# Expert layers: TensorE one tile ahead, second sends three to a tile, early write-backs behind them

## The chip, the cores and the metric

The kernel runs on one core of one Trainium2 chip. Its time is the device time in microseconds (us) of that core; the time shown is the median of three runs. Next to it stands one profiled execution, whose trace gives every row below.

## The reference, cut to what matters

Two layers, each a graph convolution and then a mixture of eight experts of which each token uses two. The change touches the experts alone:

```python
h1 = jnp.einsum('nc,ehc->neh', flat, w1)          # layer 0: 8192 tokens of 128, hidden 341
h3 = jnp.einsum('nc,ehc->neh', flat, w3)
y = jnp.einsum('neh,ech->nec', jax.nn.silu(h1) * h3, w2)
out = jnp.einsum('ne,nec->nc', gates, y)          # two of eight gates are not zero
...
h = gelu(jnp.einsum('bsd,edf->bsef', x, W1p) + b1p)   # layer 1: hidden 512
priv = jnp.einsum('bsef,efd->bsed', h, W2p) + b2p
routed = jnp.einsum('bsed,bse->bsd', priv, mask)      # two of eight again
```

## The kernel before

Tokens are sorted by expert through memory. Each token's row (128 values, an id and a gate) is sent by an indirect DMA of GpSimd (POOL) to its place in a table `rows`: 64 first sends (first choices, 128 tokens each) during the stage before the experts, and 64 second sends (second choices) at the start of the expert stage. The table is then worked off in `NT` = 71 tiles of `TS` = 256 rows. Tiles 0 to 24 hold first choices alone; from tile `PURE` = 25 on a tile may hold second choices, so SyncE (SP) starts the load of tile 25 only when all 64 second sends have landed (`route_sent_second`).

One tile j goes through these steps, each engine in its own written order, tied by semaphores:

- SP (`experts_sp`) loads the 256 rows into one of 4 buffers `xin`; a buffer is free when tile j-4 is transposed, aimed and finished.
- TensorE (PE, `experts_pe`): `turn_in` transposes the rows into bank 6 (2 matmuls); `up` multiplies with the first weights; `down` multiplies the hidden values with the second weights. The order of a tile is: its own ups, down of chunk 0, `turn_in` of tile j+1, the other downs. Layer 0 has 3 chunks (12 up instructions and 12 down instructions in the trace), layer 1 has 4 chunks (8 and 16).
- VectorE (DVE, `experts_dve`): `weights` reads the tile's expert number into a register (`value_load`) and copies that expert's weights (1066 columns in layer 0; 1028, after 128 of a bias, in layer 1); `turned` writes the tile's goals, waits for the transpose and copies it out of bank 6; in layer 0 the products of silu and the gate half; `finish` scales the result into a ring `ysb` of 18 slots.
- ScalarE (ACT): silu or gelu of each chunk.
- POOL (`experts_pool`): 64 second sends, one line each, with `give_back(j)` behind every eighth; then the remaining `give_back`s. A `give_back` is the write-back of a tile to memory (`planes`), 2 indirect DMAs; its count `freed` opens a ring slot, so `finish(j)` can't run until `give_back(j-15)` is reached.

Write-backs must be through before `fetch_second` reads the planes; so what ends TensorE's last tile ends the stage, in both layers.

Of the kernel before, what the change touches and what calls it, by code (L numbers as in the profile page):

```python
# [8 lines left out]
ALU = mybir.AluOpType  # L9
# [3 lines left out]
N = 64  # L13
P = 128
# [721 lines left out]
E8 = 8  # L736
# [23 lines left out]
RING = 18  # L760
EACH = 8
ZERO = E8 * CAP * ROW // (P * BLOCKS)

# [615 lines left out]
def uses(slot, ways):  # L1379
# [3 lines left out]

FIRST_LAYER = dict(w=NT, t=NT, xt=NT, goal=NT, ys=NT, freed=NT - 3, up=3 * NT, hs=3 * NT, hh=3 * NT,
                   down=NT)
FIRST_LAYER.update({f"xin{i}": 16 * uses(i, 4) for i in range(4)})
FIRST_LAYER.update({f"back{i}": 32 * uses(i, 3) for i in range(3)})


def experts_sp(nc, sp, S, t, route, xs, planes):  # L1390
    layer = route.layer
    s = lambda n: S(f"tile_{n}")
    past = lambda name, n: FIRST_LAYER[name] * layer + n
    route.all_sent(sp)
    sp.wait_ge(S("route_first"), layer + 1)
    for j in range(NT):
        if route.split and j == PURE:
            sp.wait_ge(S("route_sent_second"), 16 * N * sum(SPLIT[:layer + 1]))
        at = sp.value_load(t["first"][j:j + 1, 0:1], min_val=0, max_val=E8 * CAP - TS)  # L1399
        if j >= 4:  # L1400
            sp.wait_ge(s("t"), past("t", j - 3))
            sp.wait_ge(s("goal"), past("goal", j - 3))
            sp.wait_ge(s("ys"), past("ys", j - 3))
        sp.dma_start(t["xin"][j % 4], xs[bass.ds(at, TS), :].rearrange("(p h) c -> p (h c)", h=2)
                     ).then_inc(s(f"xin{j % 4}"), 16)
        if EARLY <= j < EARLY + TILES:
            fetch_early(sp, S, t, planes, layer, j - EARLY)


def experts_pool(nc, pool, S, t, route, xs, planes):  # L1410
# [17 lines left out]
    if route.split:  # L1428
        pool.wait_ge(S("route_second"), sum(SPLIT[:layer + 1]))
        route.mark_second(pool)  # L1430
        for q in range(N):
            route.send(q, 1, xs).then_inc(S("route_sent_second"), 16)
            if q % EACH == EACH - 1:
                give_back(j)
                j += 1
    for j in range(j, NT):
        give_back(j)


def experts_dve(nc, dve, own, S, t, ps, route):  # L1440
    layer = route.layer
    s = lambda n: S(f"tile_{n}")
    past = lambda name, n: FIRST_LAYER[name] * layer + n
    V, W = nc.vector, t["W"]

    def weights(j):
# [42 lines left out]
    route.all_sent(dve)  # L1489
    weights(0)  # L1490
    turned(0)
    for j in range(NT):
        if j >= 1:
            finish(j - 1)
        if j + 1 < NT:
            weights(j + 1)
        if layer == 0:
            for c, (a, w) in enumerate(CH0):
                n = 3 * j + c
                dve.wait_ge(s("hs"), past("hs", n + 1))  # L1500
                if j >= 1:
                    dve.wait_ge(s("down"), past("down", j))
                V.tensor_tensor(t["hh"][c][0:w, :], t["hs"][c][0:w, :], ps[c][0:w, TS:2 * TS], ALU.mult).then_inc(s("hh"), 1)  # L1503
# [9 lines left out]
def experts_act(nc, act, S, t, ps, layer):  # L1513
    s = lambda n: S(f"tile_{n}")
    past = lambda name, n: FIRST_LAYER[name] * layer + n
    A = nc.scalar
    n_c = CHUNKS[layer]
    for j in range(NT):
        for c in range(n_c):
            n = n_c * j + c  # L1520
            act.wait_ge(s("up"), past("up", n + 1))
            if layer == 0:
                w = CH0[c][1]
                if j >= 1:
                    act.wait_ge(s("hh"), past("hh", n - 2))
                A.activation(t["hs"][c][0:w, :], ps[c][0:w, 0:TS], ACT.Silu).then_inc(s("hs"), 1)  # L1526
            else:
                if j >= 1:
                    act.wait_ge(s("down"), past("down", j))
                A.activation(t["hh"][c], ps[c][:, 0:TS], ACT.Gelu,  # L1530
                             bias=t["wst"][j % 2][:, 2 * CH1 * P + c:2 * CH1 * P + c + 1]).then_inc(s("hh"), 1)


def experts_pe(nc, pe, S, t, ps, layer):
# [5 lines left out]
    def turn_in(j):  # L1540

        pe.wait_ge(s(f"xin{j % 4}"), past(f"xin{j % 4}", 16 * (j // 4 + 1)))
        if j >= 1:
            pe.wait_ge(s("xt"), past("xt", j))
        for h in range(2):
            ins = T.transpose(ps[6][:, h * P:(h + 1) * P], t["xin"][j % 4][:, h * ROW:h * ROW + P], t["ident"])  # L1546
        ins.then_inc(s("t"), 1)

    def up(j, c):
        w, x = t["wst"][j % 2], t["xte"][j % 2]  # L1550
        if c == 0:
            pe.wait_ge(s("w"), past("w", j + 1))
            pe.wait_ge(s("xt"), past("xt", j + 1))
        if j >= 1:
            pe.wait_ge(s("hh"), past("hh", n_c * (j - 1) + c + 1))
        if layer == 0:
            a, n = CH0[c]
            T.matmul(ps[c][0:n, 0:TS], w[:, a:a + n], x, start=True, stop=True)  # L1558
            T.matmul(ps[c][0:n, TS:2 * TS], w[:, HID0 + a:HID0 + a + n], x, start=True, stop=True).then_inc(s("up"), 1)  # L1559
        else:  # L1560
            T.matmul(ps[c][:, 0:TS], w[:, c * P:(c + 1) * P], x, start=True, stop=True).then_inc(s("up"), 1)  # L1561

    def down(j, c):
        n = CH0[c][1] if layer == 0 else P
        at = 2 * HID0 if layer == 0 else CH1 * P
        pe.wait_ge(s("hh"), past("hh", n_c * j + c + 1))
        if c == 0 and j >= 2:
            pe.wait_ge(s("ys"), past("ys", j - 1))
        for h in range(2):
            ins = T.matmul(ps[4 + j % 2][:, h * P:(h + 1) * P], t["hh"][c][0:n, h * P:(h + 1) * P],  # L1570
                           t["wst"][j % 2][0:n, at + c * P:at + (c + 1) * P], start=(c == 0 and h == 0),
# [386 lines left out]
def build(nc, d, out, scratch):  # L1958

    with ExitStack() as ctx:  # L1960
# [60 lines left out]
        t["wst"] = [room(PAY, WST[1]) for _ in range(2)]  # L2021
        xin = [room(PAY, 2 * ROW) for _ in range(4)]
        t["xin"], t["xini"] = xin, [a.bitcast(I32) for a in xin]
        for name, n in dict(xte=2, hh=4, hs=3).items():
            t[name] = [room(PAY, TS) for _ in range(n)]
        t["ysb"] = [work[:, k * TS:(k + 1) * TS].rearrange("p (h c) -> p h c", h=2) for k in range(RING)]
# [45 lines left out]
        def _(sp):  # L2072
# [127 lines left out]
```

## Time and profile before

| | us |
|---|---|
| median of 3 runs (1365.45 to 1366.93) | 1365.65 |
| the profiled execution's own time | 1366.45 |
| its span, first to last instruction | 1364.7 |
| busy in the span: PE, PEld (weight load), DVE, ACT, POOL | 1078.4, 913.4, 907.4, 598.5, 626.8 |
| mean granted TensorE clock, share of full speed | 0.939 |

Starts are counted from the first instruction of the span. Matmuls are pipelined: a merged row's length reaches to the end of its last instruction, so the spacing of starts is the time that TensorE really spends.

### The profile page before, as it was taken

Reading aid. Unit: us, or ns where it says so; the run is one execution under the profiler, and the core shown is the slowest. Engines: PE = TensorE matmul, PEld = TensorE weight load, DVE = VectorE, ACT = ScalarE, POOL = GpSimd, SP = SyncE. Lnnn points to the kernel's source line nnn. Section 1 sums busy time; section 2 is a strip of 40 time slices with the busy share of each in tenths; the row PEclk is TensorE's granted clock in tenths of the full one; section 3 lists DMA queues with packets and bytes.
Section 4 is the critical chain, followed back from the end, with each engine's and each line's share of the span. In section 5 each row is a group of like instructions: output and inputs, shape, how many; then the busy total and the mean of one; then the engine's idle time right before and its main releaser. Section 6 shows DMA issues by size and latency. Waiting matters only on the chain. (4 is left out here: it accounts for less than half of the span.)

```text
span 1364.7 us, 23928 instructions
## 1 busy us (share of the span) xinstructions
PE 1078.4 (79%) x6500; PEld 913.4 (67%) x6500; DVE 907.4 (66%) x3700; ACT 598.5 (44%) x1665; POOL 626.8 (46%) x611
## 2 busy tenths in 40 slices
PE   4555578258871899899999487799989996999990
PEld 3555567246661788788888343377767995999990
DVE  5777679858775566566677685888744553555773
ACT  2556647315540222222222397477753442444440
POOL 2000000043556777777644700014445777777754
PEclk9999999999885899999999698799999998999995
DMA  9996000000111222222243610001011332223537
GB/s 212 429 427 255 2 1 1 0 0 7 38 37 47 79 79 79 77 83 78 88 115 105 220 45 0 16 9 35 32 35 55 87 86 71 87 86 95 142 94 246
DMA packets 59268, 125.57 MB, mean 92 GB/s; under 512 B 13132, under 2 KB 39637, under 8 KB 57600
## 3 DMA queue, kind: packets, MB, share of 16 engines
q0 software_dynamic: 20000, 73.21, 14.3%
q1 hardware_dynamic: 39136, 50.84, 13.9%
q8 instruction: 53, 0.87, 0.3%
q14 instruction: 79, 0.65, 0.2%
HBM read 50.83 MB, written 74.99 MB: 92 GB/s over the span
## 5 line engine op out<-in xcount | busy, mean ns | idle before, releaser
L1423 POOL DMA_INDIRECT planes<-work,goal x284 | 297.6, 1048 | 137.9 <-DVE work L1482 62.0
L1010 POOL DMA_INDIRECT rows<-pay,slot x256 | 262.7, 1026 | 205.9 <-issue 71.2
L1570 PE MATMUL bank<-pay 128*128 128x128 f32 (+1 forms) x1988 | 275.4, 279 | 0.0
L1570 PEld LDWEIGHTS bank<-pay 128*128 128x128 f32 (+1 forms) x1988 | 262.8, 193 | 10.5 <-DVE pay L1503 0.4
L1530 ACT ACTIVATE pay<-bank,pay 128x256 f32<-128x256 f32 x284 | 125.8, 474 | 157.6 <-PE bank L1561 157.6
L1526 ACT ACTIVATE pay<-bank 128x256 f32<-128x256 f32 (+1 forms) x213 | 81.4, 382 | 252.7 <-PE bank L1559 218.1
L1561 PE MATMUL bank<-pay 128*128 128x256 f32 x568 | 136.1, 383 | 1.5 <-DVE pay L1465 1.5
L1558 PE MATMUL bank<-pay 128*128 128x256 f32 (+1 forms) x426 | 128.9, 384 | 0.6 <-DVE pay L1465 0.6
L1559 PE MATMUL bank<-pay 128*128 128x256 f32 (+1 forms) x426 | 128.5, 384 | 0.0
L1503 DVE TENSOR_TENSOR pay<-pay,bank 128x256 f32<-128x256 f32 (+1 forms) x213 | 88.8, 417 | 57.6 <-ACT pay L1526 56.4
L1455 DVE COPY pay<-wreg 128x1066 f32 (+1 forms) x142 | 104.1, 733 | 34.3 <-issue 34.3
L195 PE MATMUL bank<-u 63*64 63x2 f32 (+61 forms) x496 | 73.7, 255 | 67.3 <-DVE u L180 66.2
L195 PEld LDWEIGHTS bank<-u 63*64 63x64 f32 (+61 forms) x496 | 64.4, 217 | 72.7 <-DVE u L180 71.4
L1561 PEld LDWEIGHTS bank<-pay 128*128 128x128 f32 x568 | 103.7, 193 | 13.0 <-DVE pay L1455 1.7
L1559 PEld LDWEIGHTS bank<-pay 128*128 128x128 f32 (+1 forms) x426 | 76.7, 180 | 16.9 <-issue 0.3
L1546 PE MATMUL bank<-consts,pay 128*128 128x128 f32 x284 | 55.0, 276 | 32.2 <-DMA pay<-rows 31.3
L1558 PEld LDWEIGHTS bank<-pay 128*128 128x128 f32 (+1 forms) x426 | 71.5, 181 | 11.3 <-issue 1.1
L1784 PE MATMUL bank<-wreg,work 128*128 128x128 f32 x512 | 70.1, 284 | 11.0 <-ACT work L1843 11.0
L1784 PEld LDWEIGHTS bank<-wreg,work 128*128 128x128 f32 x512 | 63.9, 195 | 21.2 <-ACT work L1843 15.7
L714 POOL MEMSET work<- 128x868 f32 x1 | 0.8, 821 | 166.8 <-DVE u L350 166.8
L1465 DVE COPY pay<-bank 128x256 f32<-128x256 f32 x142 | 59.5, 419 | 14.2 <-PE bank L1546 14.2
L1477 DVE TENSOR_TENSOR pay<-bank,pay 128x256 f32<-128x256 f32 x71 | 30.1, 425 | 58.0 <-PE bank L1570 58.0
(409 smaller groups left out, 2019.4 us busy)
## 6 DMA issues: line engine op xcount, KB each, us to landing
rows<-pay POOLq DMA_DIRECT2D x10, 3432.0 KB, 56.1
pay<-rows SPq DMA_DIRECT2D x142, 130.0 KB
u<-planes SPq DMA_DIRECT2D x64, 256.0 KB, 3.5
planes<-work,goal POOLq DMA_INDIRECT x284
wreg<-in_w SPq DMA_DIRECT2D x1, 4264.0 KB, 24.8
wreg<-in_w SPq DMA_DIRECT2D x1, 4112.0 KB, 13.0
X<-in_x SPq DMA_DIRECT2D x2, 2048.0 KB, 20.3
rows<-pay,slot POOLq DMA_INDIRECT x256, 2.3
```

The costliest lines, as they stand in the source:

```text
L195: T.matmul(out, A[0:rows, col:col + 1].to_broadcast([rows, N]), rhs, start=True, stop=True).then_inc(hp, 1)
L1010: return self.nc.gpsimd.indirect_dma_start(out=xs, out_offset=bass.IndirectOffsetOnAxis(ap=self.t["slot"][:, k, q:q + 1], axis=0), in_=sel ...
L1423: nc.gpsimd.indirect_dma_start(out=planes, out_offset=bass.IndirectOffsetOnAxis(ap=t["goal"][:, j * 2 + h:j * 2 + h + 1], axis=0), in_=t[" ...
L1455: V.tensor_copy(t["wst"][j % 2][:, 0:WB[layer]], W[:, bass.ds(expert * WB[layer], WB[layer])]).then_inc(s("w"), 1)
L1503: V.tensor_tensor(t["hh"][c][0:w, :], t["hs"][c][0:w, :], ps[c][0:w, TS:2 * TS], ALU.mult).then_inc(s("hh"), 1)
L1526: A.activation(t["hs"][c][0:w, :], ps[c][0:w, 0:TS], ACT.Silu).then_inc(s("hs"), 1)
L1530: A.activation(t["hh"][c], ps[c][:, 0:TS], ACT.Gelu, bias=t["wst"][j % 2][:, 2 * CH1 * P + c:2 * CH1 * P + c + 1]).then_inc(s("hh"), 1)
L1558: T.matmul(ps[c][0:n, 0:TS], w[:, a:a + n], x, start=True, stop=True)
L1559: T.matmul(ps[c][0:n, TS:2 * TS], w[:, HID0 + a:HID0 + a + n], x, start=True, stop=True).then_inc(s("up"), 1)
L1561: T.matmul(ps[c][:, 0:TS], w[:, c * P:(c + 1) * P], x, start=True, stop=True).then_inc(s("up"), 1)
L1570: ins = T.matmul(ps[4 + j % 2][:, h * P:(h + 1) * P], t["hh"][c][0:n, h * P:(h + 1) * P], t["wst"][j % 2][0:n, at + c * P:at + (c + 1) * P ...
L1784: ins = T.matmul(ps[4 + 2 * (i % 2)][:, q * P:(q + 1) * P], t["sh"][c][:, q * P:(q + 1) * P], t["WS"][:, (CH1 + c) * P:(CH1 + c + 1) * P], ...
```

## The change

POOL sends the second rows in groups of `SENDS` = 3; group k waits until tile k's transpose has been copied out (`tile_xt`). The first 12 groups (`BEHIND`) carry no write-back; each later group is followed by one; after the last send, write-backs follow two per tile copied out. TensorE does the ups of tile j+1 and `turn_in` of tile j+2 ahead of the downs of tile j. For that the hidden values and up banks are doubled, `xin` has 6 buffers, the layer-0 down result has one bank (7) in place of two, and VectorE's weight copy is split in two (`weights_up` for tile j+2, `weights_down` for tile j+1), each with its own `value_load`.

The core of the diff:

```diff
+XINS = 6
-EACH = 8
+SENDS = 3
+BEHIND = 12
...
# experts_sp
-        if j >= 4:
-            sp.wait_ge(s("t"), past("t", j - 3))
+        if j >= XINS:
+            sp.wait_ge(s("t"), past("t", j - XINS + 1))
...
# experts_pool
-        for q in range(N):
-            route.send(q, 1, xs).then_inc(S("route_sent_second"), 16)
-            if q % EACH == EACH - 1:
+        for k in range(-(-N // SENDS)):
+            pool.wait_ge(s("xt"), past("xt", k + 1))
+            for q in range(k * SENDS, min(N, (k + 1) * SENDS)):
+                route.send(q, 1, xs).then_inc(S("route_sent_second"), 16)
+            if k >= BEHIND:
                 give_back(j)
                 j += 1
+        while j < k:
+            k += 1
+            pool.wait_ge(s("xt"), past("xt", min(k + 1, NT)))
+            give_back(j)
+            give_back(j + 1)
+            j += 2
     for j in range(j, NT):
         give_back(j)
...
# experts_dve
     for j in range(NT):
         if j >= 1:
             finish(j - 1)
         if j + 1 < NT:
-            weights(j + 1)
-        if layer == 0:
-            for c, (a, w) in enumerate(CH0):
...
-        if j + 1 < NT:
-            turned(j + 1)
+            weights_down(j + 1)
+        if layer == 0 and j + 1 < NT:
+            product(j + 1, 0)
+        if j + 2 < NT:
+            weights_up(j + 2)
+        if layer == 0 and j + 1 < NT:
+            product(j + 1, 1)
+        if j + 2 < NT:
+            aims(j + 2)
+        if layer == 0 and j + 1 < NT:
+            product(j + 1, 2)
+        if j + 2 < NT:
+            turned(j + 2)
...
# experts_pe
     turn_in(0)
+    for c in range(n_c):
+        up(0, c)
+    turn_in(1)
     for j in range(NT):
+        if j + 1 < NT:
+            for c in range(n_c):
+                up(j + 1, c)
+        if j + 2 < NT:
+            turn_in(j + 2)
         for c in range(n_c):
-            up(j, c)
-        down(j, 0)
-        if j + 1 < NT:
-            turn_in(j + 1)
-        for c in range(1, n_c):
             down(j, c)
```

POOL at the start of layer 0's expert stage. Before, L1003 and L1005 mark the second rows, L1010 is a send and L1423 a write-back; the names in brackets are the semaphores waited for:

```order
L1005 COPY pay<-work 128x64
L1010 DMA rows<-pay,slot 67584x130 [waits route_marked]
L1010 DMA rows<-pay,slot 67584x130 x7
L1423 DMA planes<-work,goal 16384x128 [waits tile_ys,tile_goal]
L1423 DMA planes<-work,goal 16384x128
L1010 DMA rows<-pay,slot 67584x130 x8
L1423 DMA planes<-work,goal 16384x128 [waits tile_ys,tile_goal]
L1423 DMA planes<-work,goal 16384x128
```

The same place in the change, from its eleventh group on (L1014 is a send, L1427 a write-back):

```order
L1014 DMA rows<-pay,slot 67584x130 [waits tile_xt]
L1014 DMA rows<-pay,slot 67584x130 x2
L1014 DMA rows<-pay,slot 67584x130 [waits tile_xt]
L1014 DMA rows<-pay,slot 67584x130 x2
L1014 DMA rows<-pay,slot 67584x130 [waits tile_xt]
L1014 DMA rows<-pay,slot 67584x130 x2
L1427 DMA planes<-work,goal 16384x128 [waits tile_ys,tile_goal]
L1427 DMA planes<-work,goal 16384x128
L1014 DMA rows<-pay,slot 67584x130 [waits tile_xt]
L1014 DMA rows<-pay,slot 67584x130 x2
```

The first write-back moved from behind 8 sends to behind 39, and from there on one stands behind every third send, where before one stood behind every eighth.

TensorE in a tile of layer 0 before (L1558 and L1559 are ups, L1570 downs, L1546 the transposes of the next tile):

```order
L1558 MATMUL bank<-pay 128x256 [waits tile_hh,tile_xt,tile_w]
L1559 MATMUL bank<-pay 128x256
L1558 MATMUL bank<-pay 128x256 [waits tile_hh]
L1559 MATMUL bank<-pay 128x256
L1558 MATMUL bank<-pay 85x256 [waits tile_hh]
L1559 MATMUL bank<-pay 85x256
L1570 MATMUL bank<-pay 128x128 [waits tile_ys,tile_hh]
L1570 MATMUL bank<-pay 128x128
L1546 MATMUL bank<-consts,pay 128x128 [waits tile_xt,tile_xin3]
L1546 MATMUL bank<-consts,pay 128x128
L1570 MATMUL bank<-pay 128x128 [waits tile_hh]
L1570 MATMUL bank<-pay 128x128
```

And in the change: ups of tile 2 (L1615, L1616), transposes of tile 3 (L1603), downs of tile 1 (L1635):

```order
L1615 MATMUL bank<-pay 128x256 [waits tile_hh,tile_xt,tile_w_up]
L1616 MATMUL bank<-pay 128x256
L1615 MATMUL bank<-pay 128x256 [waits tile_hh]
L1616 MATMUL bank<-pay 128x256
L1615 MATMUL bank<-pay 85x256 [waits tile_hh]
L1616 MATMUL bank<-pay 85x256
L1603 MATMUL bank<-consts,pay 128x128 [waits tile_xt,tile_xin3]
L1603 MATMUL bank<-consts,pay 128x128
L1635 MATMUL bank<-pay 128x128 [waits tile_hh,tile_ys,tile_w_down]
L1635 MATMUL bank<-pay 128x128
```

The transposes moved ahead of all the downs, and those downs belong to the tile before, so the transposes of tile 25 stand ahead of the downs of tiles 23 and 24.

VectorE in one tile of layer 0 in the change, behind the first of its two register loads (L1475 is the second; L1491 and L1480 are the two copies, L1512 the products, L1497 the goals, L1505 the copy out of bank 6, L1529 `finish` of the next round):

```order
L1491 ISA [waits tile_down]
L1491 COPY pay<-wreg 128x384
L1512 TENSOR_TENSOR pay<-pay,bank 128x256 [waits tile_hs]
L1475 TENSOR_LOAD ints
L1475 ISA x2
L1480 ISA [waits tile_up]
L1480 COPY pay<-wreg 128x682
L1512 TENSOR_TENSOR pay<-pay,bank 128x256 [waits tile_hs]
L1497 COPY_PREDICATED goal<-real,pay 128x2 [waits tile_xin4]
L1512 TENSOR_TENSOR pay<-pay,bank 85x256 [waits tile_hs]
L1505 COPY pay<-bank 128x256 [waits tile_up,tile_t]
L1529 TENSOR_TENSOR work<-bank,pay 128x256 [waits tile_down]
```

Before, there was one register load and one copy of 1066 columns, all three products came behind it, and the goals stood between the last product and the copy out of bank 6.

## Rows read from the trace of the kernel before

**Rows 1.** Head of the page.

```profile
span 1364.7 us, 23928 instructions
```

**Rows 2.** Waits of TensorE, first expert stage: total us, times, longest.

```profile
PE bank L1546 <- DMA pay<-rows: 3.6, 1, 3.6
```

**Rows 3.** Waits of TensorE, second expert stage.

```profile
PE bank L1546 <- DMA pay<-rows: 12.5, 1, 12.5
```

**Rows 4.** Chain that ended last, around the second stage's tile 25: start, us, what.

```profile
1149.20 2.29 DMA rows<-pay,slot
1152.62 2.02 DMA pay<-rows
```

**Rows 5.** Timeline, first stage: the last second send, and tile 25 (start, us, engine).

```profile
554.52 1.36 POOL L1010 DMA_INDIRECT rows<-pay,slot  x1 [0.30 <-issue]
...
560.16 0.48 PE L1546 MATMUL bank<-consts,pay 128*128 128x128 f32 x2 [3.61 <-DMA pay<-rows]
```

**Rows 6.** Timeline, second stage: tile 25.

```profile
1154.69 0.69 PE L1546 MATMUL bank<-consts,pay 128*128 128x128 f32 x2 [12.45 <-DMA pay<-rows]
```

**Rows 7.** Windows: length, PE, PEld, DVE, ACT, POOL busy (x instructions), PEclk, DMA share, GB/s.

```profile
460.26:556.17 95.91, 95.91 (x590) 85.35 (x589) 61.62 (x158) 26.00 (x69) 75.17 (x68) 1.00 0.28 76
562.59:665.55 102.96, 102.96 (x630) 91.63 (x629) 66.26 (x169) 27.61 (x73) 79.79 (x76) 0.99 0.27 80
1055.99:1141.50 85.51, 85.51 (x598) 80.79 (x598) 50.59 (x138) 40.39 (x93) 66.29 (x63) 1.00 0.29 82
1141.50:1150.47 8.97, 0.73 (x6) 0.52 (x4) 0.73 (x2) 0.80 (x2) 6.84 (x7) 0.84 0.16 52
```

**Rows 8.** Timeline, the first tiles of the first stage.

```profile
448.67 0.42 DVE L1465 COPY pay<-bank 128x256 f32<-128x256 f32 x1 [0.58 <-PE bank L1546]
...
455.56 0.41 DVE L1465 COPY pay<-bank 128x256 f32<-128x256 f32 x1
...
456.37 0.42 DVE L1482 TENSOR_TENSOR work<-bank,pay 128x256 f32<-128x256 f32 x1 [0.40 <-PE bank L1570]
...
457.65 1.04 POOL L1423 DMA_INDIRECT planes<-work,goal  x1 [2.25 <-DVE work L1482]
```

**Rows 9.** Timeline, the first tiles of the second stage.

```profile
1048.08 0.41 DVE L1465 COPY pay<-bank 128x256 f32<-128x256 f32 x1
...
1048.63 3.60 PE L1561 MATMUL bank<-pay 128*128 128x256 f32 x8 [1.45 <-DVE pay L1465]
...
1056.00 1.25 POOL L1423 DMA_INDIRECT planes<-work,goal  x1 [7.07 <-DVE work L1482]
```

**Rows 10.** Timeline, one tile in the middle of the first stage.

```profile
601.01 0.60 PE L1558 MATMUL bank<-pay 128*128 128x256 f32 x2
601.21 0.43 DVE L1482 TENSOR_TENSOR work<-bank,pay 128x256 f32<-128x256 f32 x1 [0.40 <-PE bank L1570]
...
601.97 0.72 DVE L1455 COPY pay<-wreg 128x1066 f32 x1 [0.33 <-issue]
...
603.80 0.38 ACT L1526 ACTIVATE pay<-bank 85x256 f32<-85x256 f32 x1 [0.48 <-DVE pay L1503]
...
604.62 0.41 DVE L1465 COPY pay<-bank 128x256 f32<-128x256 f32 x1
...
605.24 0.60 PE L1558 MATMUL bank<-pay 128*128 128x256 f32 x2
```

**Rows 11.** Timeline, one tile in the middle of the second stage.

```profile
1200.97 0.38 PE L1546 MATMUL bank<-consts,pay 128*128 128x128 f32 x2
...
1201.19 1.50 PE L1570 MATMUL bank<-pay 128*128 128x128 f32 x12
...
1202.53 1.89 PE L1561 MATMUL bank<-pay 128*128 128x256 f32 x8
...
1204.02 0.23 DVE L1454 COPY pay<-pay 128x128 f32 x1 [0.41 <-issue]
...
1204.26 0.61 PE L1570 MATMUL bank<-pay 128*128 128x128 f32 x4
```

More of the change, by code:

```diff
@@ L1381, in uses @@
     return len(range(slot, NT, ways))
[L1384 removed]
+FIRST_LAYER = dict(w_up=NT, w_down=NT, t=NT, xt=NT, goal=NT, ys=NT, freed=NT - 3, up=3 * NT, hs=3 * NT, hh=3 * NT,
                    down=NT)
[L1386 removed]
+FIRST_LAYER.update({f"xin{i}": 16 * uses(i, XINS) for i in range(XINS)})
 FIRST_LAYER.update({f"back{i}": 32 * uses(i, 3) for i in range(3)})
@@ L1443, in experts_dve, with weights_up, weights_down @@
     past = lambda name, n: FIRST_LAYER[name] * layer + n
-    V, W = nc.vector, t["W"]
-    def weights(j):
+    V, W, lo, all_w = nc.vector, t["W"], WU[layer], WB[layer]
+    def weights_up(j):
+        expert = dve.value_load(t["expert"][j:j + 1, 0:1], min_val=0, max_val=E8 - 1)
+        if j >= 2:
+            dve.wait_ge(s("up"), past("up", UPS[layer] * (j - 1)))
+            if layer == 1:
+                dve.wait_ge(s("hh"), past("hh", CH1 * (j - 1)))
+        V.tensor_copy(t["wst"][j % 2][:, 0:lo], W[:, bass.ds(expert * all_w, lo)]).then_inc(s("w_up"), 1)
+    def weights_down(j):
         expert = dve.value_load(t["expert"][j:j + 1, 0:1], min_val=0, max_val=E8 - 1)
@@ L1489, in experts_dve @@
     route.all_sent(dve)
-    weights(0)
+    weights_up(0)
+    weights_down(0)
+    weights_up(1)
+    aims(0)
     turned(0)
+    aims(1)
+    if layer == 0:
+        for c in range(3):
+            product(0, c)
+    turned(1)
     for j in range(NT):
@@ L1516, in experts_act @@
     A = nc.scalar
-    n_c = CHUNKS[layer]
     for j in range(NT):
-        for c in range(n_c):
-            n = n_c * j + c
-            act.wait_ge(s("up"), past("up", n + 1))
+        for c in range(CHUNKS[layer]):
+            act.wait_ge(s("up"), past("up", up_done(layer, j, c)))
+            if j >= 2:
+                act.wait_ge(s("down"), past("down", j - 1))
+            y, h = ps[up_bank(layer, j, c)], t["hid_e"][j % 2][c]
             if layer == 0:
                 w = CH0[c][1]
-                if j >= 1:
-                    act.wait_ge(s("hh"), past("hh", n - 2))
-                A.activation(t["hs"][c][0:w, :], ps[c][0:w, 0:TS], ACT.Silu).then_inc(s("hs"), 1)
-            else:
[L1528 to L1531, printed above, removed]
+                A.activation(h[0:w, :], y[0:w, 0:TS], ACT.Silu).then_inc(s("hs"), 1)
+            else:
+                if c == 0:
+                    act.wait_ge(s("w_up"), past("w_up", j + 1))
+                A.activation(h, y[:, (c % 2) * TS:(c % 2 + 1) * TS], ACT.Gelu,
+                             bias=t["wst"][j % 2][:, CH1 * P + c:CH1 * P + c + 1]).then_inc(s("hh"), 1)
 def experts_pe(nc, pe, S, t, ps, layer):
@@ L1563, in down @@
+            T.matmul(y[0:n, TS:2 * TS], w[:, HID0 + a:HID0 + a + n], x, start=True, stop=True).then_inc(s("up"), 1)
+        else:
+            if j >= 2 and c % 2 == 0:
+                pe.wait_ge(s("hh"), past("hh", n_c * (j - 2) + c + 2))
+            ins = T.matmul(y[:, (c % 2) * TS:(c % 2 + 1) * TS], w[:, c * P:(c + 1) * P], x, start=True, stop=True)
+            if c % 2 == 1:
+                ins.then_inc(s("up"), 1)
     def down(j, c):
         n = CH0[c][1] if layer == 0 else P
-        at = 2 * HID0 if layer == 0 else CH1 * P
+        at = WU[layer]
@@ L1566, in down @@
+        if c == 0:
+            pe.wait_ge(s("w_down"), past("w_down", j + 1))
+            if layer == 0 and j >= 1:
+                pe.wait_ge(s("ys"), past("ys", j))
+            if layer == 1 and j >= 2:
+                pe.wait_ge(s("ys"), past("ys", j - 1))
         pe.wait_ge(s("hh"), past("hh", n_c * j + c + 1))
-        if c == 0 and j >= 2:
-            pe.wait_ge(s("ys"), past("ys", j - 1))
         for h in range(2):
-            ins = T.matmul(ps[4 + j % 2][:, h * P:(h + 1) * P], t["hh"][c][0:n, h * P:(h + 1) * P],
+            ins = T.matmul(ps[down_bank(layer, j)][:, h * P:(h + 1) * P], t["hid_e"][j % 2][c][0:n, h * P:(h + 1) * P],
@@ L2021, in build @@
         t["wst"] = [room(PAY, WST[1]) for _ in range(2)]
-        xin = [room(PAY, 2 * ROW) for _ in range(4)]
+        xin = [room(PAY, 2 * ROW) for _ in range(XINS)]
         t["xin"], t["xini"] = xin, [a.bitcast(I32) for a in xin]
-        for name, n in dict(xte=2, hh=4, hs=3).items():
-            t[name] = [room(PAY, TS) for _ in range(n)]
+        t["xte"] = [room(PAY, TS) for _ in range(2)]
+        t["hid_e"] = [[room(PAY, TS) for _ in range(CH1)] for _ in range(2)]
         t["ysb"] = [work[:, k * TS:(k + 1) * TS].rearrange("p (h c) -> p h c", h=2) for k in range(RING)]
```

65 lines of the change are left out of this document (37 added, 28 removed).

## The prediction

> **What bounds the kernel now.** The head of the page gives the span that all starts below belong to [rows 1]. The change is in the two expert stages, so I asked first what TensorE waits for in each. The list of its waits has one long entry per stage: a single wait for a load of table rows, 3.6 us in the first [rows 2] and 12.5 us in the second [rows 3]. The chain that ended last says which load: in the second stage it passes from a send of rows (1149.20) to a load (1152.62) and on to TensorE [rows 4]. That is tile 25, the first that needs the second sends. The timeline shows the same in the first stage: the last second send starts at 554.52, tile 25 is transposed at 560.16, 5.64 us later [rows 5]; in the second stage 1149.20 to 1154.69, 5.49 us [rows 4, 6]. So up to tile 25 POOL sets the end, and a faster TensorE only waits longer there. Behind tile 25 TensorE is busy without a break to the end of the stage.
>
> How fast is POOL? The windows give length over count, from one DMA's start to that of the next one behind the window: 95.91/68 = 1.410 us beside running tiles in the first stage, 102.96/76 = 1.355 later in it, 85.51/63 = 1.357 in the second, and 8.97/7 = 1.281 in the stretch where TensorE and VectorE stand still [rows 7]. The second of these windows holds write-backs alone, the fourth mostly sends: kind matters little, neighbours matter. POOL has no slack before the last send, except two pauses before the first write-back, 2.25 us [rows 8] and 7.07 us [rows 9]. I count its queue, therefore.
>
> **The queue ahead of the last send.** Before, 64 sends and 7 write-backs of 2 DMAs: the last send is the 78th DMA. In the change groups 12 to 20 carry a write-back each, 9 in all, ahead of the last send: it is the 82nd. Besides, the queue starts later, since the first group waits for tile 0 and the second for tile 1.
>
> *First stage.* Tile 1 is copied out at 455.56 + 0.41 = 455.97; from such an end to the POOL DMA that waited for it now take 457.65 - 456.79 = 0.86 us [rows 8]. So group 1 starts at 456.8, and at one group a tile (4.17 us, below) group 12 starts 11 tiles later, at 502.7. Its 3 sends (3.8 to 4.2 us) just fit a tile. From there POOL is alone the limit: to the last send there are 27 more sends and 18 write-back DMAs, 45 intervals. Until TensorE runs out of tiles at about 555 I take 1.38 us (between 1.355 and 1.410): 38 intervals; then 7 at 1.281. The last send starts at 564.1, and with 5.5 us behind it tile 25 comes at 569.6: **+9.4 us**. Bounds: all intervals at 1.281 from 502.5 give 560.1 (+5.5); 1.410 to 555.6 from 503.4 give 565.8 (+11.1).
>
> *Second stage.* VectorE now does three register loads ahead of the first copy out of bank 6, where there was one; a load costs 0.41 us of idle time there [rows 11], so with the extra copy some 1.2 us: tile 0 is out at 1049.7 instead of 1048.49. The first ups spread over 3.4 us (their row of 3.60 less the overlap of its end [rows 9], where a later tile's is 1.89 [rows 11]); with transposes (0.22), latency and copy tile 1 is out at 1054.1, and group 1 starts at 1055.0. A tile takes 3.73 us, three sends 3.84 or more, so POOL is the limit at once: 60 sends and 18 write-back DMAs, 78 intervals. At 1.357 to about 1129, then 1.31 (VectorE copies less there, next paragraph): 1159.8, tile 25 at 1165.3: **+10.6 us**. Bounds: 1.281 throughout 1154.9 (+5.7), 1.357 throughout 1160.8 (+11.6).
>
> *The ring.* `finish(j)` waits for `give_back(j-15)`, which comes later now. In the second stage write-back 4 is behind 59 DMAs, at 1055 + 56 x 1.357 = 1131, where `finish(19)` would run at 1129; from there VectorE, then TensorE, advance with POOL (5 DMAs, 6.7 us a tile). By tile 25 that is overtaken: write-back 9 starts 1.3 us after the last send, ahead of tile 25, and later ones come every 2.7 us against 3.73 us a tile. So the ring stall is swallowed by the wait for tile 25 and costs nothing of its own; without that wait it would be some 8 us.
>
> **What TensorE has left when tile 25 arrives.** Before, it had 8 of 12 down instructions of tile 24 left in the first stage, 12 of 16 in the second. Now the transposes of tile 25 stand ahead of the downs of tiles 23 and 24: 24 and 32. A down costs (1202.53 - 1201.19)/12 = 0.112 us [rows 11]: **+1.8** and **+2.2 us**. TensorE idles for longer, with ready operands behind the waiting transpose.
>
> *Pace behind tile 25.* From [rows 11] an up is 1.73/8 = 0.216, the transposes 0.22. Layer 1: 8 x 0.216 + 16 x 0.112 + 0.22 = 3.74, which is the measured 3.73: full already, no gain. Layer 0: 12 x 0.216 + 12 x 0.112 + 0.22 = 4.15 against 605.24 - 601.01 = 4.23 [rows 10]: 0.08 us a tile, where the last down waits for the last product. The change removes that wait, since those products are then a tile old. What is late next is the copy out of bank 6: ScalarE starts the last silu 2.79 us after the tile's first up, ends at 3.17; product and goals now cost 0.40 up to the copy, and copy to next up takes 0.62: 4.19 as it stands, about 4.12 with the goals moved ahead of the product. Other VectorE work (finish, two loads of 0.33, copies of 0.26 and 0.46 by columns, two products) ends near 3.1, just ahead of that product, with POOL's interference on top. I take 4.17 and 46 tiles x 0.06 = **-2.8 us**, between -3.7 and 0. In layer 1 the VectorE chain is about 3.5 of 3.73 us; I take no loss.
>
> The six row buffers, the single down bank and the split weights only serve this; SP's loads are far ahead except at tile 25. Write-backs catch up before the end: behind the last send stand 124 DMAs, 124 x 1.41 = 175 and 124 x 1.357 = 168 us, while TensorE has 5.5 us to tile 25 and then 46 tiles left, 46 x 4.17 = 192 and 46 x 3.73 = 172 us.
>
> **Sum.** First stage 9.4 + 1.8 - 2.8 = +8.4; second 10.6 + 2.2 = +12.8; together +21.2 on the profiled execution's own 1366.45 us: 1387.6. That execution lies 0.8 us above the median of the runs, so I predict **1387 us**, 1.6% slower.
>
> **A rule on POOL's interval.** The last send of [rows 5] lasted 1.36 us and was issued while VectorE's weight copy ran; it is one of these hold-ups a tile that make 1.410 out of 1.281. The change makes two copies of one. The Trainium skill, page "SBUF — State Buffer", section "SBUF: two separate sides", says that a VectorE copy of this kind locks GpSimd out of a shared port pair, so that descriptors of a GpSimd-issued DMA can't be written until it ends. The rows agree in direction. By that rule the hold-up goes with the number and length of the copies, which speaks against the change; what it would do here is the second rival.
>
> **Rivals.**
> 1. *POOL runs undisturbed.* If VectorE's shorter copies fall between POOL's DMAs, all intervals are 1.281: (5.5 - 1.0) + (5.7 + 2.2) = +12.4, 1378 us. For it: VectorE stalls on the ring and leaves POOL alone. Against: every stretch with running tiles shows 1.355 or more. Chance 0.15.
> 2. *Two hold-ups a tile.* Each copy holds POOL up as the one copy does now, 3 x (1.410 - 1.281) = 0.39 us more a tile in the first stage (12.5 tiles, +4.9) and 2.75 x 0.076 = 0.21 in the second (some 20 tiles, +4.2): 1396 us. Here also falls VectorE missing 4.15 us. Against: the copies together move the same columns. Chance 0.17.
> 3. *Faster.* With r the interval, the sum is (45 r - 52.0 - 1.0) + (78 r - 94.2 + 2.2) = 123 r - 145: below zero only if r is under 1.18 us, if fewer changes between sends and write-backs let POOL issue quicker. At 1.10 it gives 1356 us. Nothing supports it: the smallest interval in the windows is 1.281, with nothing beside it. Chance 0.05.
> 4. *Nothing to see:* something else than the last send hides the delay at tile 25. The waits name only that load; chance 0.04.
>
> **How the numbers follow.** The forecast (1382 to 1392) has 0.59. The range 1376 to 1396 takes in rival 1 and most of rival 2. A measurement of this kernel can tell about 0.2% (2.7 us) from no change; by the cases slower has 0.90, the same 0.04, faster 0.06.
>
> **What the changed profile would show.** The waits of TensorE for the load at tile 25: about 15 us in the first stage, some 20 or more in the second, part of it perhaps as waits on VectorE before. The last second send at 564 and 1160 on the old time axis (the second plus 8 us); POOL's first send behind the first copy out of bank 6; 4.15 to 4.2 us a tile in the first stage and 3.73 in the second behind tile 25. I am wrong if the last send isn't later, if its delay isn't handed to TensorE's end, or if VectorE's longer list becomes the bound (over 4.25 or 3.8 us a tile).

## The result, and the profile after

| | before | after |
|---|---|---|
| median of 8 runs, us | 1365.83 (1361.71 to 1366.93) | 1392.16 (1387.45 to 1394.49) |
| profiled execution: own time, span, us | 1366.45, 1364.7 | 1394.72, 1392.9 |
| granted clock, mean of the execution | 0.939 | 0.926 |

The ratio is 1.0191, interval 1.0174 to 1.0209: 26.3 us slower by the medians, where 21.2 were forecast.

All of the forecast's stage sums start at the first transposes, so each stage is measured from there to the start of VectorE's last product out of a down bank. The timeline of after in the first stage (the first tile, POOL's first two groups, the last second send, tile 25, the end; it answers to [rows 5, 8]):

```profile
451.99 0.69 PE L1603 MATMUL bank<-consts,pay 128*128 128x128 f32 x2 [15.52 <-DMA pay<-rows]
...
454.01 0.99 POOL L1014 DMA_INDIRECT rows<-pay,slot  x1 [5.43 <-DVE pay L1505]
...
459.74 0.98 POOL L1014 DMA_INDIRECT rows<-pay,slot  x1 [2.16 <-DVE pay L1505]
...
566.33 0.98 POOL L1014 DMA_INDIRECT rows<-pay,slot  x1 [0.30 <-issue]
...
571.74 0.69 PE L1603 MATMUL bank<-consts,pay 128*128 128x128 f32 x2 [14.27 <-DMA pay<-rows]
...
769.30 0.42 DVE L1529 TENSOR_TENSOR work<-bank,pay 128x256 f32<-128x256 f32 x1 [1.11 <-PE bank L1635]
```

The rows show the chain of the forecast: POOL waits for each tile's copied-out rows (5.43, 2.16), its last second send comes 114.3 us behind the first transposes (before: 106.6), tile 25 follows 5.4 us later, and TensorE has by then stood for 14.27 us. The same in the second stage (it answers to [rows 6, 9]), with one finish and one write-back of which more below:

```profile
1058.99 0.44 PE L1603 MATMUL bank<-consts,pay 128*128 128x128 f32 x2 [0.85 <-DVE X L1947]
...
1062.67 0.99 POOL L1014 DMA_INDIRECT rows<-pay,slot  x1 [12.33 <-DVE pay L1505]
...
1067.39 1.05 POOL L1014 DMA_INDIRECT rows<-pay,slot  x1 [1.16 <-DVE pay L1505]
...
1072.18 0.98 POOL L1014 DMA_INDIRECT rows<-pay,slot  x1 [1.18 <-DVE pay L1505]
...
1076.73 0.98 POOL L1014 DMA_INDIRECT rows<-pay,slot  x1 [0.88 <-DVE pay L1505]
...
1155.57 0.43 DVE L1529 TENSOR_TENSOR work<-pay 128x256 f32<-128x256 f32 x1
...
1162.40 0.98 POOL L1427 DMA_INDIRECT planes<-work,goal  x1 [0.30 <-issue]
...
1171.37 0.98 POOL L1014 DMA_INDIRECT rows<-pay,slot  x1 [0.30 <-issue]
...
1177.22 0.69 PE L1603 MATMUL bank<-consts,pay 128*128 128x128 f32 x2 [20.41 <-DMA pay<-rows]
...
1357.40 0.42 DVE L1524 TENSOR_TENSOR pay<-bank,pay 128x256 f32<-128x256 f32 x1 [0.30 <-issue]
```

From starts alone, us:

| | before | after | more | forecast |
|---|---|---|---|---|
| first stage: first transposes to tile 25 | 112.2 | 119.7 | +7.5 | +9.4 |
| tile 25 to the end | 197.4 | 197.6 | +0.2 | -1.0 |
| second stage: first transposes to tile 25 | 108.0 | 118.2 | +10.3 | +10.6 |
| tile 25 to the end | 174.7 | 180.2 | +5.5 | +2.2 |

The two stages take 7.7 and 15.8 us more, 23.5 together. The profiled executions differ by 28.3 us. The other 4.8 lie in stages that the change doesn't touch: the first transposes alone come 4.0 us later (447.95, 451.99). One stretch of such a stage, as windows (columns as in [rows 7]), first of before and then of after:

```profile
300.00:350.00 50.00, 42.03 (x244) 32.75 (x243) 38.69 (x167) 23.29 (x44) 22.42 (x20) 0.93 0.03 10
```

```profile
300.00:350.00 50.00, 41.56 (x213) 32.08 (x212) 36.46 (x156) 22.39 (x42) 20.04 (x18) 0.84 0.03 9
```

This stretch is the same in both kernels. It got a granted clock of 0.93 in one execution and 0.84 in the other, and did less in 50 us (244 TensorE instructions, 213). Over all profiles below, the time outside the two stages lies between 765 and 777 us (before 772, after 777). So the table that follows gives the stages beside the medians.

### The profile page after: what moved, and what is told of

The parts are those of the page before. It is cut to its first block and busy times, and to the rows that moved or that the text cites. A ratio compares the mean times of both kernels' runs of the same rounds, so it can differ in the third digit from the quotient of the medians.

```text
span 1392.9 us, 24517 instructions
## 1 busy us (share of the span) xinstructions
PE 1084.4 (78%) x6500; PEld 909.0 (65%) x6500; DVE 929.5 (67%) x3842; ACT 592.6 (43%) x1665; POOL 611.6 (44%) x611
## 3 DMA queue, kind: packets, MB, share of 16 engines
q1 hardware_dynamic: 39136, 50.84, 13.7%
## 5 line engine op out<-in xcount | busy, mean ns | idle before, releaser
L1014 POOL DMA_INDIRECT rows<-pay,slot x256 | 256.0, 1000 | 233.6 <-issue 69.9
L1427 POOL DMA_INDIRECT planes<-work,goal x284 | 289.0, 1018 | 154.7 <-DVE work L1529 81.8
L1635 PE MATMUL bank<-pay 128*128 128x128 f32 (+1 forms) x1988 | 247.7, 277 | 0.6 <-issue 0.6
L1635 PEld LDWEIGHTS bank<-pay 128*128 128x128 f32 (+1 forms) x1988 | 236.0, 194 | 0.9 <-issue 0.7
L1587 ACT ACTIVATE pay<-bank,pay 128x256 f32<-128x256 f32 x284 | 119.3, 471 | 178.5 <-PE bank L1620 176.9
L1620 PE MATMUL bank<-pay 128*128 128x256 f32 x568 | 139.4, 389 | 3.5 <-DVE pay L1505 3.1
L1615 PE MATMUL bank<-pay 128*128 128x256 f32 (+1 forms) x426 | 129.0, 385 | 1.7 <-DVE pay L1505 1.7
L1616 PE MATMUL bank<-pay 128*128 128x256 f32 (+1 forms) x426 | 127.6, 381 | 0.0
L1480 DVE COPY pay<-wreg 128x682 f32 (+1 forms) x142 | 74.4, 524 | 63.4 <-ACT pay L1587 26.3
L1512 DVE TENSOR_TENSOR pay<-pay,bank 128x256 f32<-128x256 f32 (+1 forms) x213 | 88.6, 416 | 19.6 <-ACT pay L1583 14.6
L1603 PE MATMUL bank<-consts,pay 128*128 128x128 f32 x284 | 55.7, 279 | 51.1 <-DMA pay<-rows 50.2
L1616 PEld LDWEIGHTS bank<-pay 128*128 128x128 f32 (+1 forms) x426 | 76.5, 180 | 16.7
L1603 PEld LDWEIGHTS bank<-consts,pay 128*128 128x128 f32 x284 | 40.4, 144 | 69.0 <-DMA pay<-rows 51.2
L1615 PEld LDWEIGHTS bank<-pay 128*128 128x128 f32 (+1 forms) x426 | 71.2, 180 | 12.9 <-issue 2.3
L1852 PEld LDWEIGHTS bank<-wreg,work 128*128 128x128 f32 x512 | 64.0, 196 | 21.2 <-ACT work L1911 15.7
L1491 DVE COPY pay<-wreg 128x384 f32 (+1 forms) x142 | 59.5, 419 | 23.3 <-issue 23.0
## 6 DMA issues: line engine op xcount, KB each, us to landing
X<-in_x SPq DMA_DIRECT2D x2, 2048.0 KB, 20.2
```

Source lines behind the costliest of these rows:

```text
L1014: return self.nc.gpsimd.indirect_dma_start(out=xs, out_offset=bass.IndirectOffsetOnAxis(ap=self.t["slot"][:, k, q:q + 1], axis=0), in_=sel ...
L1427: nc.gpsimd.indirect_dma_start(out=planes, out_offset=bass.IndirectOffsetOnAxis(ap=t["goal"][:, j * 2 + h:j * 2 + h + 1], axis=0), in_=t[" ...
L1512: V.tensor_tensor(h, h, ps[up_bank(0, j, c)][0:w, TS:2 * TS], ALU.mult).then_inc(s("hh"), 1)
L1587: A.activation(h, y[:, (c % 2) * TS:(c % 2 + 1) * TS], ACT.Gelu, bias=t["wst"][j % 2][:, CH1 * P + c:CH1 * P + c + 1]).then_inc(s("hh"), 1)
L1615: T.matmul(y[0:n, 0:TS], w[:, a:a + n], x, start=True, stop=True)
L1616: T.matmul(y[0:n, TS:2 * TS], w[:, HID0 + a:HID0 + a + n], x, start=True, stop=True).then_inc(s("up"), 1)
```

## The experiments

Measured, for all kernels together: the median, the ratio to the kernel before from runs on the same chip, the two expert stages, the wait of TensorE for rows at tile 25, and where the last second send starts behind the first transposes (each pair: first, second stage; us).

| kernel | median (runs) | ratio, 95% | stages | wait | last send |
|---|---|---|---|---|---|
| before | 1365.83 (8) | | 309.6, 282.6 | 3.6, 12.5 | 106.6, 102.5 |
| after | 1392.16 (8) | 1.0191 [1.0174, 1.0209] | 317.3, 298.4 | 14.3, 20.4 | 114.3, 112.4 |
| e1_old_queue | 1373.81 (4) | 1.0101 [1.0062, 1.0140] | 310.3, 290.1 | 7.7, 13.7 | 107.8, 103.8 |
| e2_new_queue_alone | 1382.94 (4) | 1.0158 [1.0130, 1.0186] | 320.2, 292.7 | 13.9, 21.5 | 116.3, 111.3 |
| e3_no_gate | 1368.14 (10) | 1.0044 [1.0023, 1.0064] | 311.2, 285.1 | 6.5, 8.6 | 107.6, 98.5 |
| e4_behind17 | 1363.70 (10) | 1.0000 [0.9978, 1.0022] | 305.3, 285.0 | none | 102.2, 99.2 |
| e5_no_gate_behind17 | 1350.17 (6) | 0.9911 [0.9881, 0.9941] | 301.9, 274.2 | none | 93.8, 85.3 |
| e6_old_order_no_gate_behind17 | 1346.87 (5) | 0.9874 [0.9845, 0.9904] | 304.1, 273.3 | none | 95.6, 88.0 |
| e7_no_adds | 1390.66 (5) | 1.0199 [1.0166, 1.0231] | 317.0, 294.0 | 14.2, 20.2 | 114.2, 110.2 |
| e8_all_sends_first | 1362.62 (10) | 0.9978 [0.9962, 0.9994] | 310.2, 277.6 | none | 84.2, 77.0 |

### The queue and the order, one at a time

The theory is that POOL's queue makes the loss; the rival is that the new order on TensorE and VectorE makes it. e1_old_queue is the changed kernel with the loop of before on POOL:

```diff
-        for k in range(-(-N // SENDS)):
-            pool.wait_ge(s("xt"), past("xt", k + 1))
-            for q in range(k * SENDS, min(N, (k + 1) * SENDS)):
-                route.send(q, 1, xs).then_inc(S("route_sent_second"), 16)
-            if k >= BEHIND:
+        for q in range(N):
+            route.send(q, 1, xs).then_inc(S("route_sent_second"), 16)
+            if q % EACH == EACH - 1:
                 give_back(j)
                 j += 1
-        while j < k:
-            k += 1
-            pool.wait_ge(s("xt"), past("xt", min(k + 1, NT)))
-            give_back(j)
-            give_back(j + 1)
-            j += 2
```

> The changed kernel with POOL's old queue: no wait for copied-out tiles, a write-back behind every eighth second send. Queue theory (the last second send's place in POOL's queue sets tile 25): the last send is again the 78th DMA and starts early; only the pause before the first write-back is some 2.5 to 3 us longer, since tile 0 is finished a tile's ups later. First stage +1.5, second stage about +8.5 (pause, later start, 20 more downs behind tile 25, slower last tiles), so about 1376 us. Rival (TensorE's order and VectorE's longer list cost the time): stays near 1390 us.

e2_new_queue_alone puts the removed lines of this diff, with SENDS = 3 and BEHIND = 12, into the kernel before.

> The kernel before with the new POOL queue alone (groups of three behind copied-out tiles, write-backs from the thirteenth group on). Queue theory: the last send some 10 us later in each stage, so about 1386 us, with TensorE's waits at tile 25 near 14 and 23 us. Rival (TensorE's order and VectorE's list): within 2 us of the kernel before, 1366 us.

TensorE's waits for rows at tile 25, of e1 and then of e2 (line, total us, times, longest; first stage, then second):

```profile
PE bank L1596 <- DMA pay<-rows: 7.7, 1, 7.7
...
PE bank L1596 <- DMA pay<-rows: 13.7, 1, 13.7
```

```profile
PE bank L1555 <- DMA pay<-rows: 13.9, 1, 13.9
...
PE bank L1555 <- DMA pay<-rows: 21.5, 1, 21.5
```

The long waits go with the queue, whichever order the other engines have. By the stages, the new queue alone costs 20.7 us and the new order alone 8.2, of 23.5 for both; 7.5 of the order's 8.2 are in the second stage, where e1's last send starts 1.3 us later than before and the rest falls behind it. So the queue is most of the loss, and the order, by itself, costs something too. The interval of e1's ratio reaches from 8.5 to 19 us over before, so its size stands on the profile.

### What in the queue costs

Two things delay the last send: the waits for a tile's rows to be copied out (the gates), and the nine write-backs ahead of it. e3_no_gate takes the gates away:

```diff
-            pool.wait_ge(s("xt"), past("xt", k + 1))
...
-            pool.wait_ge(s("xt"), past("xt", min(k + 1, NT)))
```

> The changed kernel without the waits for copied-out tiles in POOL's queue; the order of sends and write-backs is unchanged. Queue theory: sends start before tile 0 again, the last is still the 82nd DMA: about 5 us earlier in the first stage, 12 us in the second, so about 1375 us. Rival (the waits cost nothing, since three sends fit a tile): 1392 us, no change.

e4_behind17 keeps them and lets the write-backs begin five groups later, four of them ahead of the last send:

```diff
-BEHIND = 12
+BEHIND = 17
```

> The changed kernel with write-backs starting five groups later (18th group instead of 13th), gates kept: 4 write-backs instead of 9 ahead of the last send, 10 DMAs fewer. Queue theory: 11 us less in the first stage, 13 us less in the second, about 1368 us. Rival (held-back write-backs block VectorE's finish through the ring of 18 slots): the stall moves to tiles 18 to 22 and the time stays above 1380 us.

e5_no_gate_behind17 makes both edits.

> The changed kernel with both: no waits for copied-out tiles, and write-backs from the 18th group on. Queue theory: the last send is the 72nd DMA and starts early, so tile 25's rows land about when TensorE gets there; the waits of 15 and 20 us go, with the slow-clock stretch and the blocked downs behind them: about 1349 us. Rival (another wait takes their place, finish on the ring or rows that land late): 1360 us or more.

Without gates the waits shrink to these (e3):

```profile
PE bank L1601 <- DMA pay<-rows: 6.5, 1, 6.5
...
PE bank L1601 <- DMA pay<-rows: 8.6, 1, 8.6
```

and with fewer write-backs ahead the wait for rows is gone from both stages. The longest ones that are left in the second stage, of e4 and of e5:

```profile
PE bank L1620 <- DVE pay L1480: 5.2, 4, 3.3
```

```profile
PE bank L1618 <- issue: 0.2, 1, 0.2
```

What e4 shows there is the ring: VectorE's products into it wait for POOL five times in that stage, 10.6 us in all, and TensorE's waits for the weights come behind them.

By the stages, taking the gates away gives 19.4 us, five write-backs fewer give 25.4, both together 39.6. The medians, not all from one chip, say some 24, 28 and 42. e5 is faster than the kernel before, with the changed kernel's order: the loss was in the queue's numbers and waits, not in the idea to send first.

### The order, without the queue's delay

e6_old_order_no_gate_behind17 is the kernel before with the queue of e5:

```diff
+SENDS = 3
+BEHIND = 17
...
-        for q in range(N):
-            route.send(q, 1, xs).then_inc(S("route_sent_second"), 16)
-            if q % EACH == EACH - 1:
+        for k in range(-(-N // SENDS)):
+            for q in range(k * SENDS, min(N, (k + 1) * SENDS)):
+                route.send(q, 1, xs).then_inc(S("route_sent_second"), 16)
+            if k >= BEHIND:
                 give_back(j)
                 j += 1
+        while j < k:
+            k += 1
+            give_back(j)
+            give_back(j + 1)
+            j += 2
```

> The kernel before with that queue alone (groups of three, no waits, write-backs from the 18th group on), TensorE and VectorE as before. Queue theory: its waits of 3.6 and 12.5 us go with their slow-clock stretches of some 1.5 us each: about 1347 us, and the same within 4 us as the run with TensorE one tile ahead, whose 0.08 us a tile in the first stage stands against slower last tiles in the second. Rival (TensorE one tile ahead is what lets TensorE run through): 1355 us or more.

Its longest wait in the second stage is this one, behind a wait of VectorE for a ring slot of 3.9 us:

```profile
PE bank L1568 <- DVE pay L1462: 3.0, 1, 3.0
```

Both intervals lie below 1 (0.9881 to 0.9941 and 0.9845 to 0.9904), and they overlap. e6 is the fastest kernel of this study, and faster than the kernel before and the changed one. With the same queue, TensorE a tile ahead is 2.2 us shorter in the first stage (301.9, 304.1) and 0.9 longer in the second (274.2, 273.3), one profile each: no net gain that the medians show.

### The late tiles of the second stage

The forecast took no loss there. In after, from about tile 59 on, a tile takes more than the 3.73 us of before:

```profile
1310.51 0.38 PE L1603 MATMUL bank<-consts,pay 128*128 128x128 f32 x2
...
1312.44 0.68 DVE L1686 TENSOR_TENSOR X<-X,u 128x512 f32<-128x512 f32 x1
1313.04 0.41 DVE L1524 TENSOR_TENSOR pay<-bank,pay 128x256 f32<-128x256 f32 x1
1313.48 0.43 DVE L1529 TENSOR_TENSOR work<-pay 128x256 f32<-128x256 f32 x1
...
1314.42 0.38 PE L1603 MATMUL bank<-consts,pay 128*128 128x128 f32 x2
...
1315.45 0.68 DVE L1480 COPY pay<-wreg 128x516 f32 x1 [0.42 <-ACT pay L1587]
1316.12 0.41 DVE L1505 COPY pay<-bank 128x256 f32<-128x256 f32 x1
1316.46 0.67 DVE L1686 TENSOR_TENSOR X<-X,u 128x512 f32<-128x512 f32 x1
...
1318.43 0.38 PE L1603 MATMUL bank<-consts,pay 128*128 128x128 f32 x2
```

The tiles are 3.91 and 4.01 us apart, and the products of finish (L1524, L1529) come right behind the add of a plane (L1686) with no idle time noted: VectorE is late, not TensorE. To test it, e7_no_adds leaves the early adds of the first plane in the second layer out, so its output lacks them; their wait and their count stay:

```diff
-            add_plane(V, dve, S, t, layer, j - EARLY - 1, "early", 4)
+            if layer == 1:
+                T = j - EARLY - 1
+                dve.wait_ge(S(f"early{T % 4}"), 16 * (TILES // 4 * layer + T // 4 + 1))
+                V.nop().then_inc(S("early_add"), 1)
+            else:
+                add_plane(V, dve, S, t, layer, j - EARLY - 1, "early", 4)
```

> The changed kernel without the second layer's adds of the first plane (16 adds of 0.68 us on VectorE between tiles 55 and 70; the output lacks them). Theory: the slow last tiles of the second stage (3.9 to 4.1 us) are VectorE's longer list plus these adds; without them 3.73 us a tile and 2.7 us less, about 1389.5 us. Rival (POOL's write-backs or the fetches of planes slow them): the tiles stay at 3.9 to 4.1 us and the time at 1392 us.

Two late tiles of e7, and a product of finish between them:

```profile
1297.14 0.38 PE L1608 MATMUL bank<-consts,pay 128*128 128x128 f32 x2
...
1299.34 0.42 DVE L1524 TENSOR_TENSOR pay<-bank,pay 128x256 f32<-128x256 f32 x1 [0.47 <-PE bank L1640]
...
1300.87 0.38 PE L1608 MATMUL bank<-consts,pay 128*128 128x128 f32 x2
```

They are 3.73 us apart again, and finish waits for TensorE (0.47). The mean of the last 13 tiles is 3.76 us in e7 and 3.93 in after; it is 3.92 to 3.94 in e1, e3, e4 and e5 too, and 3.73 in before, e2, e6 and e8. From tile 25 to the end e7 takes 178.2 us instead of 180.2. The adds are therefore off the path in the order of before, and on it in the changed kernel's longer list: about 2.0 us. Whether the list's length or its order decides that, no run separates. The medians can't show that: the intervals of e7 and after overlap.

### What the ring waits for

By the forecast the second stage had to stall from tile 19 on, and the profile of after shows no such stall. e8_all_sends_first is e6 with BEHIND = 22, so that nothing but the ring can hold the tiles.

```diff
-BEHIND = 17
+BEHIND = 22
```

> The kernel before with all 64 second sends first and without waits for tiles, every write-back behind them (TensorE and VectorE as before). It asks how the ring of 18 slots holds VectorE. Reading A, as in the prediction: finish of tile j runs only once POOL executes the write-back of tile j-15; then finish of tile 18 waits until about 98 us after the first stage's start instead of 88, and likewise in the second: some 23 us more than with write-backs from the 18th group, about 1370 us. Reading B: it needs only tile j-18's write-back landed, since POOL's counts run ahead of its DMAs: stalls of some 4 and 8 us at tile 18, about 1359 us. In both no wait for rows at tile 25.

Around the second stage's tile 18 in e8 (the finish of tile 17, the two DMAs of write-back 0, the finish of tile 18, the second DMAs of write-backs 1 and 2, the first DMA of write-back 3):

```profile
1119.86 0.42 DVE L1489 TENSOR_TENSOR work<-pay 128x256 f32<-128x256 f32 x1
...
1126.74 0.98 POOL L1424 DMA_INDIRECT planes<-work,goal  x1 [0.30 <-issue]
1128.03 0.98 POOL L1424 DMA_INDIRECT planes<-work,goal  x1 [0.31 <-issue]
...
1130.40 0.43 DVE L1489 TENSOR_TENSOR work<-pay 128x256 f32<-128x256 f32 x1 [6.84 <-POOLq L1421]
...
1130.59 1.09 POOL L1424 DMA_INDIRECT planes<-work,goal  x1 [0.30 <-issue]
...
1133.41 0.98 POOL L1424 DMA_INDIRECT planes<-work,goal  x1 [0.30 <-issue]
1134.70 1.43 POOL L1424 DMA_INDIRECT planes<-work,goal  x1 [0.30 <-DMA planes<-work,goal]
```

The finish of tile 18 runs 2.37 us behind the start of write-back 0's second DMA, and 4.30 us ahead of write-back 3's. By the forecast's reading it would have had to come behind write-back 3. The rows decide for the second theory, that a finish waits until the tile 18 places earlier has landed. So does the pace: behind one gap of 12.06 us between the transposes of tiles 20 and 21 the next tiles come after 4.58 and 3.73 us, not every 6.7. The time does not decide between the two: 1362.62 lies between the 1370 and the 1359 that they gave. e8's last second send is the earliest of all, and it is slower than e6 by 6.1 us in the first stage and 4.3 in the second: the ring now sets the end.

## Why the prediction held, and where its steps missed

**The mechanism.** It said that the last second send, put back from the 78th to the 82nd DMA of POOL's queue behind a later start, hands its delay to tile 25 and to the end of the stage. That is what after shows, and e2 shows it with the queue alone; e3, e4 and e5 take the delay away in parts. The forecast of 1387 us is 5 us short of 1392. Of the stages' 2.3 us too little, its terms missed by -1.9, +1.2, -0.3 and +3.3, so part of the closeness is luck.

**The first stage's delay: 7.5 instead of 9.4 us.** Windows of after, from group 12 to the send of the last second group, then its part beside running tiles and its part in the wait, as in [rows 7]:

```profile
505.41:567.61 62.20, 52.06 (x323) 45.25 (x321) 36.38 (x101) 14.93 (x39) 48.17 (x46) 0.96 0.23 69
505.41:555.76 50.35, 50.35 (x316) 44.24 (x315) 34.82 (x98) 13.78 (x36) 39.06 (x37) 1.00 0.25 74
562.48:567.61 5.13, 0.00 (x0) 0.00 (x0) 0.00 (x0) 0.00 (x0) 3.91 (x4) 0.50 0.15 52
```

Group 12 starts 53.4 us behind the first transposes, where 54.7 were forecast: group 1 starts 7.75 us behind them (459.74 - 451.99) and not 8.85, and the 11 tiles from there came every 4.15 us and not every 4.17. The 45 intervals then took 60.9 us (566.33 - 505.42), 1.353 each, where 61.4 were forecast. Beside tiles the interval is 50.35/37 = 1.361, alone 5.13/4 = 1.283. This makes 1.3 + 0.5 of the 1.9 us.

**The pace of the first stage held.** Two tiles of after (it answers to [rows 10]):

```profile
600.32 0.60 PE L1615 MATMUL bank<-pay 128*128 128x256 f32 x2
...
603.86 0.41 DVE L1505 COPY pay<-bank 128x256 f32<-128x256 f32 x1
...
604.47 0.60 PE L1615 MATMUL bank<-pay 128*128 128x256 f32 x2
```

This tile takes 4.15 us instead of 4.23, the mean behind tile 25 is 4.17. The copy out of the bank ends 0.20 us ahead of the next up, as close as the forecast had put it. The stretch behind tile 25 as a whole came out 1.2 us longer than the sum of the forecast's two terms. By the starts of the transposes, three parts make that up: from tile 25 to 26 it takes 6.26 us instead of 5.86 (+0.4); the next 44 tiles take 183.5 instead of 185.9 (-2.4 where -2.8 was forecast); from tile 70 to the end it takes 7.8 instead of 5.6 (+2.2 where +1.8 was forecast for the downs left). In the last part the downs of tile 70 start late, behind the finish of tile 69:

```profile
767.17 0.41 DVE L1529 TENSOR_TENSOR work<-bank,pay 128x256 f32<-128x256 f32 x1
...
767.68 1.57 PE L1635 MATMUL bank<-pay 128*128 128x128 f32 x12 [0.56 <-issue]
```

They wait for it by the written order, as layer 0 has one down bank now. The forecast had taken the single bank as free.

**The second stage's delay came out near: 10.3 against 10.6 us,** in part because two misses cancel. The forecast had POOL as the limit from group 1 on. In the rows of the second stage it still waits for copied-out tiles ahead of groups 2 and 3 (1.18 and 0.88 us, where 0.30 is the gap between two sends); from there it was the limit, as the windows show, at shorter intervals than the forecast's 1.357:

```profile
1076.72:1172.65 95.93, 80.08 (x554) 74.17 (x552) 51.80 (x152) 36.96 (x88) 73.67 (x73) 0.93 0.26 76
1076.72:1153.41 76.69, 76.69 (x533) 71.33 (x532) 48.86 (x144) 34.74 (x83) 59.00 (x58) 1.00 0.29 82
```

95.93/73 = 1.314 in all, 76.69/58 = 1.322 beside running tiles. From group 1 to the last send it took 104.0 us (1171.37 - 1067.39), where 104.8 were forecast.

**The term that failed: the second stage behind tile 25.** The forecast gave it 2.2 us, "In layer 1 the VectorE chain is about 3.5 of 3.73 us; I take no loss". It measured 5.5. The 2.2 us for the downs left held: from tile 70 to the end it takes 2.3 us more than before. The chain of about 3.5 us left out that late tiles carry an add of 0.68 us more: the last 13 tiles take 2.6 us more than before, and without the adds (e7) the whole stretch is about 2.0 us shorter. A few earlier tiles of 3.83 to 3.85 us make the 31 tiles from 26 on 0.7 us longer; the cause of that was not tested. The forecast had named this as a way to be wrong (a VectorE list over 3.8 us a tile), and did not price it.

**A step that did not happen: the ring's stall.** The forecast had VectorE stand from tile 19 of the second stage, at 6.7 us a tile, until tile 25's wait swallowed it. In after the finish of tile 22 starts at 1155.57, and write-back 7, for which it should have waited, at 1162.40; tiles 19 to 24 came every 3.73 us. The step was wrong and cost the sum nothing, since it was priced at nothing. e8 showed what stands in its place.

**The rivals.** POOL undisturbed (1378) is excluded by the 1.361 us beside tiles. Faster needed an interval under 1.18 us. Two hold-ups a tile (1396) needed more than the 1.410 and 1.357 of [rows 7]; 1.361 and 1.322 are less. e6 and e5 have the same queue, without gates, the first with one weight copy a tile and the second with two. From the 37th second send to the last, first stage (e6, then e5):

```profile
493.13:542.56 49.43, 49.43 (x304) 43.94 (x303) 31.75 (x81) 13.40 (x36) 38.75 (x35) 1.00 0.28 80
```

```profile
492.55:541.02 48.47, 48.47 (x302) 42.48 (x301) 33.22 (x93) 13.37 (x35) 37.80 (x35) 1.00 0.30 79
```

And the same in the second stage:

```profile
1079.80:1127.17 47.37, 47.37 (x330) 44.70 (x330) 26.83 (x73) 22.91 (x52) 36.67 (x35) 1.00 0.29 84
```

```profile
1073.60:1119.81 46.21, 46.21 (x325) 43.05 (x324) 29.15 (x87) 21.26 (x51) 35.53 (x35) 1.00 0.30 86
```

The interval is 1.412 us with one copy and 1.385 with two, and 1.353 and 1.320 in the second stage: two copies of the same columns together hold POOL up no more than the one. The two kernels also differ in the order of TensorE and VectorE; no run had a different number of copies alone. The Trainium skill, page "SBUF — State Buffer", section "SBUF: two separate sides", says that while such a VectorE copy runs GpSimd can't write the descriptors of its DMAs. The trace agrees in so far as POOL is slower beside tiles than alone (1.361, 1.283). The time came near this rival's for another reason, VectorE's late tiles. Nothing to see is excluded by the waits.

**What stays open.** The medians differ by 26.3 us, the stages by 23.5. In the profiled pair the rest is in unchanged stages at a lower granted clock; whether the runs without a profile lose there too, no run here can say. Why a tile now and then takes 0.1 us more in the changed order stays open as well.

## What to carry to other kernels

Count the transfers ahead of the one that a later stage waits for, in a queue that runs in order: four more of them and a gate at its head cost two stages some 18 us here, and holding the less urgent ones back about as far as the buffers allow won 16 to 17 us, while holding back all of them lost most of that again. To put an engine a tile ahead gained nothing here, neither while the queue set when the tiles arrive nor without its delay. The longer list on VectorE, which had slack, cost time mostly in those tiles in which other work is added to it.

## What the runs showed of the hardware that was not expected

A count that POOL makes with an instruction of its own, behind DMAs in the program, does not say that these DMAs have run. In e8 the finish of tile 18 waits for a count made at L1421; it stands in the program right ahead of write-back 3 and behind write-backs 1 and 2. The finish ran at 1130.40, and by the rows above the second DMA of write-back 1 started only at 1130.59, that of write-back 2 at 1133.41. So the count was made while at least three DMAs that stand ahead of it were still to start. In after the finish of tile 22 ran 6.83 us ahead of the DMA behind its count. The forecast's ring step took the place of the DMAs for that of the count, which is a bound from above only.
